# Context keys of layer 0 in column groups: thirteen products at 32 rows each, four to a bank, spread by on-chip transfers

## The edit

Each range's product is now made once, with 32 output rows instead of 128: four ranges go into four column groups of TensorE and so to the four quarters of one bank, and three banks and one quarter of a fourth hold all thirteen. All of it stands ahead of the x projection. ScalarE copies a bank at a time into a new buffer, rounding (`high`), VectorE corrects it (`halve`), and the SyncE queue sends each range twice, to rows 0 to 31 and 64 to 95 of `key_stack`: 26 transfers inside the chip, issued after the first three row loads of C. GpSimd now writes the rows of ones (`fill_rows`). The ranges among the delta projections and at the end of the block are gone, and the output projection takes all tiles of the first half of the features, then all of the second, instead of both for each tile. The factors per row come from a new `half_sel_all`, and some semaphores are merged.

```diff
-    BANK = (4, 5, 6, 7, 0, 2, 3, 0, 0, 1, 0, 1, 0)
-    LATE = 8
-
-    AFTER = {7: 5, 10: 9, 11: 10, 12: 11}
-
-    def __init__(self, k, banks):
+    GROUPS = P // TERMS
+    BLOCKS = -(-len(RANGES) // GROUPS)
+    FIRST_BANK = 4
+
+    def __init__(self, k, banks, halves):
         self.k = k
-        self.banks = banks
+        self.banks, self.halves = banks, halves
...
-    def bank(self, r):
-        return self.banks[:, self.BANK[r], 0:self.RANGES[r][1]]
...
+    def ranges(self, b):
+        return list(enumerate(self.RANGES))[b * self.GROUPS:(b + 1) * self.GROUPS]
+
+    def extent(self, b):
+
+        some = self.ranges(b)
+        return slice(0, TERMS * len(some)), slice(0, max(n for _, (_, n) in some))
+
+    def bank(self, b):
+        rows, cols = self.extent(b)
+        return self.banks[rows, self.FIRST_BANK + b, cols]
+
+    def block(self, b):
+        rows, cols = self.extent(b)
+        return self.halves[rows, b, cols]
...
-                                        w_kv[:, 0:HD].unsqueeze(1).to_broadcast([P, 4, HD]))
-        ins.then_inc(self.rep_ready, 1)
+        nc.gpsimd.tensor_copy(k.wk_rep[:].rearrange("p (r e) -> p r e", e=HD),
+                              w_kv[:, 0:HD].unsqueeze(1).to_broadcast([P, 4, HD])).then_inc(self.rep_ready, 1)
...
+    def fill_rows(self, pool):
+
+        nc, k = self.k.nc, self.k
+        pool.wait_ge(self.rep_ready, 1)
+        for i, lo in enumerate((TERMS, P // 2 + TERMS)):
+            pool.wait_ge(self.rep_zeroed, 2 + i)
+            nc.gpsimd.memset(k.key_stack[lo:lo + P // 2 - TERMS, 0:CTX].bitcast(F32), 1.0).then_inc(self.rep_zeroed, 1)
+        pool.wait_ge(self.rep_zeroed, 4)
...
-    def make(self, pe, r):
+    def make(self, pe, b):
 
         nc, k = self.k.nc, self.k
-        c0, n = self.RANGES[r]
-        if r == 0:
+        if b == 0:
             pe.wait_ge(self.ctx_loaded[0], 16)
             pe.wait_ge(self.rep_ready, 1)
-        if c0 <= self.CUT * P < c0 + n:
-            pe.wait_ge(self.ctx_loaded[1], 16)
-        if r in self.AFTER:
-            pe.wait_ge(self.k_done, self.AFTER[r])
-        nc.tensor.matmul(self.bank(r), k.wk_rep[:], k.ctx_T[:, c0:c0 + n], start=True, stop=True).then_inc(self.k_made, 1)
-
-    def high_on_act(self, act, r):
-        act.wait_ge(self.k_made, r + 1)
-        self.k.nc.scalar.activation(self.columns(r), self.bank(r), ACT.Identity, bias=self.k.shift_one[:]).then_inc(self.k_high, 1)
-
-    def high_on_dve(self, dve, r):
-        dve.wait_ge(self.k_made, r + 1)
-        self.k.nc.vector.tensor_scalar(self.columns(r), self.bank(r), self.k.shift_one[:], None, ALU.add).then_inc(self.k_high, 1)
-
-    def halve(self, dve, r):
-        dve.wait_ge(self.k_high, r + 1)
-        self.k.nc.vector.scalar_tensor_tensor(out=self.columns(r), in0=self.columns(r).bitcast(F32), scalar=self.k.half_sel[:],
-                                              in1=self.bank(r), op0=ALU.mult, op1=ALU.add).then_inc(self.k_done, 1)
+        for r, (c0, n) in self.ranges(b):
+            if c0 <= self.CUT * P < c0 + n:
+                pe.wait_ge(self.ctx_loaded[1], 16)
+            lo = TERMS * (r % self.GROUPS)
+            ins = nc.tensor.matmul(self.banks[lo:lo + TERMS, self.FIRST_BANK + b, 0:n], k.wk_rep[:], k.ctx_T[:, c0:c0 + n],
+                                   start=True, stop=True)
+        ins.then_inc(self.k_made, 1)
+
+    def high(self, act, b):
+        act.wait_ge(self.k_made, b + 1)
+        self.k.nc.scalar.copy(self.block(b), self.bank(b)).then_inc(self.k_high, 1)
+
+    def halve(self, dve, b):
+        dve.wait_ge(self.k_high, b + 1)
+        rows, _ = self.extent(b)
+        self.k.nc.vector.scalar_tensor_tensor(out=self.block(b), in0=self.block(b).bitcast(F32), scalar=self.k.half_sel_all[rows, :],
+                                              in1=self.bank(b), op0=ALU.mult, op1=ALU.add).then_inc(self.k_done, 1)
+
+    def lay(self, sp):
+
+        for r, (c0, n) in enumerate(self.RANGES):
+            b, lo = r // self.GROUPS, TERMS * (r % self.GROUPS)
+            sp.wait_ge(self.k_done, b + 1)
+            for to in (0, P // 2):
+                sp.dma_start(self.k.key_stack[to:to + TERMS, c0:c0 + n].bitcast(F32),
+                             self.halves[lo:lo + TERMS, b, 0:n].bitcast(F32)).then_inc(self.k_laid, 16)
+
+    def laid(self, eng):
+        eng.wait_ge(self.k_laid, 16 * 2 * len(self.RANGES))
...
                 for n in range(NS):
                     load_c(sp, n)
+                    if n == DEPTH - 1:
+                        keys.lay(sp)
 
                 for n in range(NS - DEPTH, NS):
                     c_is_loaded(sp, n)
+                keys.laid(sp)
...
                 keys.replicate(pool, w_kv)
+                keys.fill_rows(pool)
                 keys.replicate_queries(pool)
...
-                for r in range(4):
-                    keys.make(pe, r)
+                for b in range(keys.BLOCKS):
+                    keys.make(pe, b)
...
-                keys.make(pe, 4)
-                pe.wait_ge(keys.k_done, 4)
+                pe.wait_ge(keys.k_done, keys.BLOCKS)
                 pe.wait_ge(dbc_copied, 1)
                 for s in range(2):
                     for h in range(2):
                         ins = nc.tensor.matmul(half(xz[2 + s], h), w_dt[:, s * P:(s + 1) * P], dbc[0:DR, h * HALF:(h + 1) * HALF],
                                                start=True, stop=True)
                     ins.then_inc(dlt_ready, 1)
-                    keys.make(pe, 5 + s)
                 for t in range(NT):
                     ins = nc.tensor.transpose(banks[:, 1, t * ROWS:(t + 1) * ROWS], dbc[:, t * P:(t + 1) * P],
                                               k.ident[0:ROWS, 0:ROWS])
-                ins.then_inc(dbc_turned, 1)
-                keys.make(pe, 7)
-
+                ins.then_inc(dbc_ready, 1)
...
-                    elif m == STEPS - 2:
-                        pe.wait_ge(scanned, STEPS - 1)
-                        for r in range(keys.LATE, keys.LATE + 2):
-                            keys.make(pe, r)
                     if m > 0:
                         add_read(pe, m - 1)
-                keys.make(pe, keys.LATE + 2)
                 add_read(pe, STEPS - 1)
-                for r in range(keys.LATE + 3, len(keys.RANGES)):
-                    keys.make(pe, r)
-
-                pe.wait_ge(gated, 2)
-                for t in range(NT):
-                    for s in range(2):
+
+                pe.wait_ge(scanned, STEPS)
+                for s in range(2):
+                    pe.wait_ge(gated, s + 1)
+                    for t in range(NT):
                         ins = nc.tensor.matmul(out_ps[:, t, :], read(s)[:, t * P:(t + 1) * P], w_out[:, s, :],
-                                               start=(s == 0), stop=(s == 1))
+                                               start=(s == 0 and t % 4 == 0), stop=(s == 1), skip_group_check=True)
                 ins.then_inc(out_ready, 1)
...
-                for r in range(4):
-                    keys.high_on_act(act, r)
+                for b in range(keys.BLOCKS):
+                    keys.high(act, b)
                 act.wait_ge(loaded, 16 * LOADS)
                 nc.scalar.activation(a_neg[:], a_log[:], ACT.Exp).then_inc(a_exp, 1)
-                keys.high_on_act(act, 4)
...
-                for r in range(keys.LATE, len(keys.RANGES)):
-                    keys.high_on_act(act, r)
...
-                for r in range(4):
-                    keys.halve(dve, r)
+                for b in range(keys.BLOCKS):
+                    keys.halve(dve, b)
                 dve.wait_ge(dbc_ready, 1)
                 nc.vector.tensor_copy(dbc[:], xz[1][0:ROWS, :]).then_inc(dbc_copied, 1)
                 dve.wait_ge(a_exp, 1)
                 nc.vector.tensor_scalar(a_neg[:], a_neg[:], -1.0, None, ALU.mult)
-                keys.halve(dve, 4)
                 for s in range(2):
                     dve.wait_ge(act_step, 2 * s + 1)
-                    nc.vector.tensor_scalar(delta[:, s, :], xz[2 + s], b_dt[:, s:s + 1], 0.0, ALU.add, ALU.max)
-                    keys.high_on_dve(dve, 5 + s)
-                    keys.halve(dve, 5 + s)
-                keys.high_on_dve(dve, 7)
-                keys.halve(dve, 7)
-
-                dve.wait_ge(dbc_turned, 1)
+                    link(nc.vector.tensor_scalar(delta[:, s, :], xz[2 + s], b_dt[:, s:s + 1], 0.0, ALU.add, ALU.max))
+
+                dve.wait_ge(dbc_ready, 2)
...
-                for r in range(keys.LATE, keys.LATE + 3):
-                    keys.halve(dve, r)
...
                     nc.vector.tensor_tensor(read(s), y[s], zs[:, s, :], ALU.mult).then_inc(gated, 1)
-                for r in range(keys.LATE + 3, len(keys.RANGES)):
-                    keys.halve(dve, r)
```

(36 more changed lines are left out.)

## The computation

```python
# first part: scan over 16 states
xz = x @ W_in.T; xc, z = split(xz)                 # 256 + 256 columns
xc = silu(causal_conv4(xc))
dbc = xc @ W_xproj.T                               # dlt (8), B (16), C (16)
delta = softplus(dlt @ W_dt.T + b_dt)
h = exp(delta * A) * h + delta * B * xc            # along 1024 tokens, 16 states
y = (sum_n h * C + xc * D) * silu(z)
x = layernorm(x + y @ W_out.T)
# second part: attention to the context, 16 heads, one key and value head of 8
kvp = ctx @ w_kv                                   # 6404 x 16
k, v = kvp[:, :8], kvp[:, 8:]
x = layernorm(x + softmax(q @ k.T / sqrt(8)) @ v @ w_concat)
```

## Baseline

| | |
|---|---|
| median time of three runs | 2021.26 us (2020.17 to 2021.42) |
| profiled execution, its own time | 2021.39 us |
| its span in the trace | 2019.7 us |
| mean granted clock of TensorE over the span | 0.987 |
| busy: TensorE, VectorE, ScalarE, GpSimd | 97%, 76%, 69%, 5% |
| granted clock, 18 to 31, 31 to 43, 43 to 51, 51 to 128 us | 0.95, 0.50, 0.55, 1.00 |
| first four key products, from 18.37 | 3.67 us |
| x projection (L573), from 22.81 | 3.60 us |
| Ln on ScalarE (L646), two from 39.00 | 2.00 us |
| first scan step (L747) | at 50.98 |
| norm after the block (L207) | at 149.64 |
| second part of the context, 1538 KB, from issue to landing | 11.1 us |

### Profiler output for the unedited kernel

How to read it: one execution, slowest core, us unless ns; L and a number is a source line. 1 busy time by engine, 2 the same in 40 slices (tenths; PEclk the granted TensorE clock), 3 DMA queues, 4 the chain that set the end, 5 groups by cost and what they waited for, 6 DMA issues and landing times. The chain is left out here.

```text
span 2019.7 us, 36560 instructions
## 1 busy us (share of the span) xinstructions
PE 1960.6 (97%) x14461; PEld 990.5 (49%) x14461; DVE 1535.8 (76%) x2844; ACT 1403.1 (69%) x2523; POOL 99.0 (5%) x84
## 2 busy tenths in 40 slices
PE   7999999999999999999999999999999998999997
PEld 3555644444444444444444444444344444777755
DVE  6878899999999999999999961333788865444334
ACT  5974588888888888888888887332588873443321
POOL 0860000000000000000000000001100000000000
PEclk7999999999999999999999999999999999999999
DMA  4210000000000000000000000231000000000010
GB/s 146 84 53 0 1 2 2 2 1 2 1 1 2 2 1 2 2 1 2 2 1 2 2 1 2 76 121 50 1 1 1 1 1 0 1 1 1 17 29 29
DMA packets 24982, 32.57 MB, mean 16 GB/s; under 512 B 5935, under 2 KB 20303, under 8 KB 24558
## 3 DMA queue, kind: packets, MB, share of 16 engines
q1 hardware_dynamic: 23630, 28.17, 4.4%
q10 hardware_dynamic: 1184, 2.10, 0.3%
HBM read 29.61 MB, written 0.65 MB: 15 GB/s over the span
## 5 line engine op out<-in xcount | busy, mean ns | idle before, releaser
L1119 DVE TENSOR_REDUCE sb_max_partial<-ps_max_ps 128x1 f32<-128x512 f32 (+1 forms) x1664 | 977.2, 662 | 42.5 <-PE ps_max_ps L886 41.7
L1103 ACT ACTIVATE sb_probs<-ps_score_ps 128x512 f32<-128x512 f32 (+1 forms) x1632 | 874.4, 597 | 118.2 <-PE ps_score_ps L1024 71.7
L1024 PE MATMUL ps_score_ps<-sb_q_stack,sb_key_stack 64*128 64x512 f32 x1632 | 587.2, 444 | 3.9 <-ACT sb_probs L1103 3.4
L886 PE MATMUL ps_max_ps<-sb_key_stack,sb_q_stack 64*128 64x512 f32 (+1 forms) x1560 | 555.2, 437 | 0.0
L1013 PE MATMUL ps_acc_ps<-sb_probs,sb_val_ones 128*32 128x256 f32 x6528 | 465.0, 387 | 0.2 <-ACT sb_probs L1103 0.2
L1024 PEld LDWEIGHTS ps_score_ps<-sb_q_stack,sb_key_stack 64*128 64x128 f32 x1632 | 275.9, 184 | 321.4 <-ACT sb_probs L1103 257.6
L886 PEld LDWEIGHTS ps_max_ps<-sb_key_stack,sb_q_stack 64*128 64x128 f32 x1560 | 265.0, 184 | 9.7 <-DVE sb_max_partial L1119 7.4
L1013 PEld LDWEIGHTS ps_acc_ps<-sb_probs,sb_val_ones 128*32 128x32 f32 x6528 | 156.3, 108 | 207.5 <-issue 140.8
L1771 DVE TENSOR_REDUCE sb_s_max_partial<-ps_s_ps 128x1 f32<-128x512 f32 x256 | 158.5, 683 | 24.5 <-PE ps_s_ps L1617 24.4
L1758 ACT ACTIVATE sb_s_probs<-ps_s_ps 128x512 f32<-128x512 f32 x256 | 140.8, 597 | 30.8 <-PE ps_s_ps L1645 22.6
L1992 DVE TENSOR_SCALAR_CACHE_REDUCE sb_x_scores<-ps_x_score_ps 128x1024 f32<-128x1024 f32 (+1 forms) x56 | 62.0, 1110 | 69.4 <-PE ps_x_score_ps L1979 69.4
(11 more groups left out here) (310 smaller groups left out, 1869.0 us busy)
## 6 DMA issues: line engine op xcount, KB each, us to landing
sb_val<-c_rows SPq DMA_DIRECT2D x16, 512.0 KB, 3.7
sb_e_gate_rows<-e_gate_dram SPq DMA_DIRECT2D x15, 512.0 KB, 3.9
sb_e_w<-L_ffn_rW SPq DMA_DIRECT2D x30, 128.0 KB, 2.1
sb_e_w<-L_ffn_W_T SPq DMA_DIRECT2D x24, 128.0 KB, 2.1
sb_ctx_T<-ctx_T SPq DMA_DIRECT2D x1, 1664.0 KB, 10.1
sb_ctx_T<-ctx_T ACTq DMA_DIRECT2D x1, 1538.0 KB, 11.1
sb_x_T<-x_T SPq DMA_DIRECT2D x1, 512.0 KB, 3.9
sb_x_tok<-x ACTq DMA_DIRECT2D x1, 512.0 KB, 13.1
```

Of the source, the lines that this page charges most:

```text
L886: nc.tensor.matmul(bank((blk, u))[:, 0:n], queries, keys, start=True, stop=True).then_inc(tile_ready, 1)
L1024: nc.tensor.matmul(score_ps[:, e % 3, :], k.key_stack[rows(blk), c * P:(c + 1) * P], q_stack[rows(blk), blk // 2, j * HALF:(j + 1) * HALF] ...
L1103: nc.scalar.activation(probs[0:n, c % 3, j * HALF:(j + 1) * HALF], score_ps[0:n, e % 3, :], ACT.Exp).then_inc(exp_done, 1)
L1119: nc.vector.tensor_reduce(partial[:, blk % 2, h, r:r + 1], bank((blk, u))[:, 0:RANGES[r][1]], AX.X, ALU.max).then_inc(tile_used, 1)
```

## Measured

The kernel needs nearly the same time, 0.21% less.

| | before | after |
|---|---|---|
| median | 2021.26 us (15 runs, 2019.8 to 2024.2) | 2017.39 us (15 runs, 2015.09 to 2019.35) |
| ratio | | 0.9979, 95% interval 0.9971 to 0.9987 |
| profiled execution, its span | 2021.39, 2019.7 | 2018.38, 2016.7 |
| mean granted clock of TensorE | 0.987 | 0.985 |

What follows compares the result with a forecast made beforehand. TensorE was taken to bound most of the kernel, but short chains between engines the first 150 us, where the change acts. Gains of 3.3 (front) and 4.8 (end) sum to 8.1 us, so 2013.2 us, range 2009.5 to 2017.6.

Steps and rivals of the forecast that it cites:

- 2.6 to 4.6 us at the front: First 150 us: with key work out of the chain, the delta sum starts at 37.5 to 39.5; 3.3 us gained likeliest.
- 4.8 at the end of the block: Block's end: without key products, read-outs end at 140.6 and the output projection starts 4.8 us earlier at the same length.
- a loss of 0.9 us: Before the x projection: all thirteen key products stand ahead of it and move it back by 0.9 us.
- The price of the thirteen products: Ahead of the x projection: nine wait for the second context load until about 20.7; the last ends near 23.7.
- its way to the other side: Slower case: sparser TensorE drops to half clock, 3.6 us more on the x projection, 2 on the projections; slower chance 0.04.
- The rival of the forecast: Column groups do not overlap, 0.92 us per product, x projection 7 us late, near 2025 us; slower by over 0.2%: 0.04.
- The 26 transfers: Transfers following the first three row loads: they have until 156 us, and nothing was expected from them.

## Review

### Why the total fell inside the range and half of the gain did not come

The forecast was 2013.2 us with a range of 2009.5 to 2017.6, and 2017.39 lies just inside. The direction was right, the gain 3.9 us instead of 8.1. That it lies inside is in part luck. The forecast had two gains: 2.6 to 4.6 us at the front, where the delta sum (VectorE adds up delta's two parts) was to start earlier, and 4.8 at the end of the block. By these terms alone the time is 2011.9 to 2013.9 us, and the upper end of the range had 3.7 us more with no cause named for them. Of the two gains one came and the other did not: the last scan step came 1.07 us later than before, not earlier.

**Main cause of the shortfall: GpSimd's two fills of 32x6404 ones, 11.35 us from 8.10, which the forecast did not price at all.** GpSimd writes the rows of ones in `key_stack` there. The fills hold the f32 tensor_scalar that opens each convolution on VectorE: 1.78 and 2.05 us instead of 0.75, together 2.3 us more, on the path to the x projection, which starts 2.41 us later. TensorE waits 3.64 us for its input, and the x projection runs partly at the half clock, 5.29 us instead of 3.60. With the fills moved to 31.71, behind ScalarE's first Abs, the kernel was 7.8 us faster than before the change, at 2012.51 us, and the last scan step came 2.98 us earlier than before the change. With the fills added alone to the kernel before, its median rose by 4.2 us, and the x projection again started at 25.22 and took 5.29. The profile of that run shows only 1.58 us of it at the norm after the block, for its second delta projection ran at full clock (1.98 us instead of 3.78); where the rest lies stays open.

**How the hold works, as far as the trace shows.** The single fills took 5.43 and 5.87 us, so they ended at 13.53 and 19.45; the tensor_scalar beside each ended at 14.07 and 20.00, 0.54 and 0.55 us later, though they had started 1.24 and 1.50 us before those ends. In the kernel before with the fills added, the first started 1.39 us before the fill's end, took 1.94 us, and again ended 0.55 us behind the fill. That speaks for waiting for the fill's end, not for running more slowly. The fills lost time too: the second, which began while the waiting tensor_scalar ran, took 5.87 us, where each took 5.43 or 5.44 with the fills moved. Fills of another length were not tried. The scalar_tensor_tensor taps next to the same fills were not touched: three took 3.93 us with and without them. The Trainium skill, "SBUF — State Buffer", section "Who interferes with whom", says that a VectorE instruction in a 2-port mode, which tensor_scalar can be, and a GpSimd instruction exclude each other for the whole instruction, and that a VectorE instruction with two SBUF inputs contends only with GpSimd instructions that read SBUF. The trace agrees on both, with the 0.54 and 0.55 us and the unchanged 3.93 us. The other direction shows too: GpSimd's query weights, which read SBUF, took 5.56 us beside those taps and 2.76 in the kernel before, where they ran after them.

**The forecast that the last block's end would start the output projection 4.8 us earlier** was right: it gave 4.84 us from the last scan step to the output projection, with the second gate inside the projection's first half as said. Two things make this up, the key products that are gone from the block's end and the new order of the output projection; no run separated them.

**The forecast that the delta sum would start at 37.5 to 39.5** missed, for it came at 42.49. Its reason was that the key work between the projections of `dbc` and `delta` goes, so that ScalarE's softplus work alone sets the pace. That held with the fills out of the way: the sum came at 38.56, 3.53 us earlier than before the change, where 3.3 was the likeliest forecast. The closeness is again partly luck, for the 3.3 held a loss of 0.9 us that did not come (below). What failed was the step before it: the forecast took the x projection's input to come when it had come before, and put the fills at nothing.

**The price of the thirteen products** was off in the safe direction. The forecast had the last one end at 23.7, with nine of them waiting for the second context load until 20.7. By the code seven of them wait for it, and in the trace before, the load was issued at 7.24, so its 11.1 us end near 18.4 and not at 20.7. Nine products from 20.7 on, at the 1.14 us for four that the forecast used, would also end near 23.3 and not at 23.7. They ran without a gap from 18.40 to 21.57, so that load was there; 3.17 us for the work of 12.5 full products is 0.25 us for each, against 0.92 before. The 0.9 us that this was to cost did not come: with the fills late, the x projection stood at 22.86, where it had been at 22.81.

**The clock** was a term that the forecast had only in its way to the other side, as what a sparser TensorE would bring. In the changed kernel the stretch from 25 to 31 us stood at 0.72 of full clock and that from 52 to 59 at 0.64, where it had been 0.90 and 1.00. It shows at three places. The x projection (5.29 us instead of 3.60) goes back to the fills: it took 5.29 in the kernel before with the fills alone, 3.60 with the fills moved, and 3.63 with the fills left but unread matmuls put into TensorE's idle time. The delta projections took 5.88 us, much as before the change (1.95 and 3.78), but the key products between them are gone; they took 4.06 with the unread matmuls and 6.00 with the fills moved, so the fills do not decide them. The second scan step (5.96 us behind the first instead of 4.07) stayed at 5.84 with the fills moved and at 6.04 with the unread matmuls; with the fills added to the kernel before, which keeps all its key products, it was 6.30. So neither the fills nor the missing products are needed for it, and its cause stays open. It cost little by the end: from the first to the last scan step it took 83.30 us in the changed kernel, 83.18 with the fills moved and 82.98 before the change. How much of the whole time the clock decides is not settled either: with the unread matmuls and the fills left, the kernel took 2015.02 us, 5.28 less than before the change, against 3.87 without them, and the intervals of the two overlap. The Trainium skill, "TensorE: Matmul & The Clock Gate", section "What's actually happening", says that low clock is TensorE's resting state and activity releases it; the traces agree, for the clock fell within the x projection that followed the 3.64 us wait, and stayed full over it (1.00 from 25 to 31 us) after 3.70 us of unread matmuls.

**The rival of the forecast** had column groups that do not overlap, with 0.92 us for each product and near 2025 us for the kernel; it is out by the 3.17 us. The 26 transfers, from which the forecast expected nothing, cost nothing that can be seen: their issue ran from 35.02 to 52.51, and the next row load of C was not issued before 62.45, after the reads that it waits for.

### What to carry to other kernels

Price what a change puts on an idle engine, too: 11.35 us of fills on GpSimd that no instruction ahead of the x projection waited for still held VectorE's first taps by 2.3 us. Place long GpSimd fills beside VectorE work that reads PSUM (a tensor_scalar kept its 1.28 us) or has two tensor inputs (three taps kept their 3.93 us), not beside an f32 tensor_scalar from SBUF to SBUF. And when work is taken off TensorE in a stretch of short chains, count what its clock will do to the matmuls that stay.

### What the runs showed of the hardware

- A VectorE tensor_scalar of 128x1024 f32 from SBUF to SBUF ended 0.54 or 0.55 us after the GpSimd fill that it met, with starts 1.24 to 1.50 us before the fill's end; alone it takes 0.75 us.
- A GpSimd fill of 32x6404 f32 took 5.43 us, and 5.87 us when it began while such a waiting tensor_scalar ran.
- Products with 32 output rows in four column groups overlapped almost fully: 26 passes in 3.17 us, 0.122 us each, where a pass in the first four products before took 0.46 us (3.67 us for eight). As a whole this is about 3.6 times faster (12.5 products of 0.92 us against 3.17).
- The same kernel's clock differs between executions: the changed kernel's times went from 2015.09 us at a mean clock of 0.988 to 2019.35 us at 0.984.
